# VectorE's gate of a pair one period later in its order, and low halves made by GpSimd from the eleventh pair on

**Trace summary.** One profiled execution on the slowest core, in us unless ns is written; L12 is line 12 of the kernel. 1 busy time (PEld: TensorE's weight loads), 2 busy tenths in 40 slices (PEclk: granted clock), 3 DMA queues, 4 the chain that ended last, 5 costly groups with the idle time before them and its releaser, 6 DMA issues. The chain is left out here.

```text
span 516.3 us, 15451 instructions; the slowest of 8 cores (506.5 to 516.3 us)
## 1 busy us (share of the span) xinstructions
PE 438.3 (85%) x5951; PEld 252.4 (49%) x5951; DVE 373.1 (72%) x896; ACT 357.0 (69%) x662; POOL 324.6 (63%) x363
## 2 busy tenths in 40 slices
PE   1468798989989999998764998999999889877996
PEld 1132355555545555555442566667777554322331
DVE  5914698988978988889667778687465668666663
ACT  3344577878877878777325988999987579666553
POOL 0123488887888877787537888999986000850655
PEclk9955799999999999999889899998899979999999
DMA  4154655565556566653003010111000000000000
GB/s 117 41 114 133 202 158 177 175 160 170 147 127 162 139 151 171 181 136 101 23 1 92 23 48 27 54 40 48 30 1 2 0 1 1 2 0 0 1 20 23
DMA packets 33414, 41.29 MB, mean 80 GB/s; under 512 B 4483, under 2 KB 26395, under 8 KB 33340
## 3 DMA queue, kind: packets, MB, share of 16 engines
q1 hardware_dynamic: 26428, 34.00, 23.0%
q10 hardware_dynamic: 6912, 6.29, 5.3%
HBM read 31.37 MB, written 8.91 MB: 78 GB/s over the span
## 5 line engine op out<-in xcount | busy, mean ns | idle before, releaser
L533 DVE TENSOR_REDUCE mx<-P 128x16 bf16<-128x1024 f32 x64 | 77.5, 1212 | 28.4 <-PE P L268 26.2
L912 POOL TENSOR_TENSOR HL<-HS,HH 128x512 f16<-128x512 f32 x72 | 82.9, 1161 | 12.3 <-ACT HH L857 11.3
L472 POOL TENSOR_TENSOR zh<-ES 128x512 f32<-128x512 f32 x64 | 81.7, 1277 | 11.7 <-ACT ES L407 11.5
L407 ACT ACTIVATE ES<-P 128x1024 f32<-128x1024 f32 x64 | 65.4, 1022 | 10.9 <-PE P L278 10.7
L855 ACT ACTIVATE HS<-P,WR 128x512 f32<-128x512 f32 x72 | 50.4, 700 | 10.3 <-PE P L740 9.7
L481 POOL TENSOR_TENSOR VV<-v,rz 128x256 f32<-128x256 f32 x64 | 39.7, 620 | 26.9 <-DVE rz L545 20.0
L460 POOL TENSOR_TENSOR x<-xg,x 128x512 f16<-128x512 f32 x16 | 18.6, 1163 | 55.5 <-ACT x L354 49.5
L763 PE MATMUL P<-WH,HH 128*128 128x128 f16 x288 | 52.9, 222 | 0.0
L763 PE MATMUL P<-WH,HL 128*128 128x128 f16 x288 | 52.9, 222 | 0.0
L763 PE MATMUL P<-WL,HH 128*128 128x128 f16 x288 | 52.9, 222 | 0.0
L268 PE MATMUL P<-QM,KS 96*64 96x256 f16 x512 | 42.9, 292 | 10.8 <-DMA QM<-qk_scratch 8.9
(11 more groups left out here) (357 smaller groups left out, 1347.4 us busy)
## 6 DMA issues: line engine op xcount, KB each, us to landing
qk_scratch<-qk SPq DMA_DIRECT2D x32, 256.0 KB, 4.1
QM<-qk_scratch SPq DMA_DIRECT2D x192, 32.0 KB
KS<-qk_scratch ACTq DMA_DIRECT2D x48, 128.0 KB
WR<-in_experts SPq DMA_DIRECT2D x9, 514.5 KB, 3.8
xg<-in_xT SPq DMA_DIRECT2D x16, 256.0 KB, 4.8
cg<-in_ctxT SPq DMA_DIRECT2D x16, 256.0 KB, 5.0
WR<-in_experts SPq DMA_DIRECT2D x8, 384.0 KB, 4.1
X<-in_xT SPq DMA_DIRECT2D x1, 512.0 KB, 6.4
```

The costliest lines, as they stand in the source:

```text
L407: nc.scalar.activation(ES[:, n % ERING], s, ACT.Exp, scale=DH ** -0.5 / WSCALE ** 2).then_inc(exped, 1)
L472: nc.gpsimd.tensor_tensor(zh[:, n % ZRING], e[:, :, 0:L // 2], e[:, :, L // 2:L], ALU.add).then_inc(halved, 1)
L533: nc.vector.tensor_reduce(mx[:, n % 2], S[n % 2].rearrange("p u (h l) -> p (u h) l", l=L), AX.X, ALU.max).then_inc(maxed, 1)
L912: nc.gpsimd.tensor_tensor(HL[:, n % 2, c], HS[:, n % 2, c], HH[:, n % 2, c], ALU.subtract).then_inc(low_done, 1)
```

**Starting point.**

| | us |
|---|---|
| median of 3 runs | 515.55 (512.39 to 520.7) |
| profiled execution | 518.05 |
| its span (slowest core, core 5) | 516.3 |
| spans of the eight cores | 506.5 to 516.3 |
| TensorE busy | 438.3 (85%) |
| VectorE busy | 373.1 (72%) |
| ScalarE busy | 357.0 (69%) |
| GpSimd busy | 324.6 (63%) |
| ScalarE `high` (L1501), 32 in the group | 20.0, mean 627 ns |
| GpSimd `low` (L1562), 18 in the group | 20.5, mean 1156 ns |

**Computes.**

```python
scores = sigmoid(xf @ gate_weight.T)           # 32 experts, 6 chosen of each token
combine = zeros((T, E)).at[token, topk_idx].add(tw)
def expert_step(acc, inp):
    gu, dn, c = inp
    g = xf @ gu[:I].T                          # I = 64
    u = xf @ gu[I:].T
    o = silu(g) * u @ dn.T
    return acc + c[:, None] * o, None
sh = silu(xf @ shared_gate_w.T) * (xf @ shared_up_w.T)
out = routed + sh @ shared_down_w.T
```

**Modification.** In period n VectorE makes the gate of the pair whose `up` and silu lie in period n - 1, in place of the one of period n. TensorE's and ScalarE's order of `up` and silu stays. And `LOWS` is 10 in place of 14: the low halves of pairs 10 to 13 are made by GpSimd, and ScalarE's `widen` and VectorE's `low` of these four pairs are gone.

```diff
-        EARLY, LEAD, LOWS = 14, 16, 14
+        EARLY, LEAD, LOWS = 14, 16, 10
...
                 weight(n)
                 if 0 <= n - 1 < LOWS:
                     low(n - 1)
-                for m in up_in(n):
+                for m in up_in(n - 1):
                     gate(m)
                 if n == PAIRS + 3:
                     result(0)
```

**After the run.** New time over old: 0.9843, so faster.

The changed kernel takes 509.74 us as the median of 17 runs, against 516.96 us for the kernel before, likewise of 17. Its time is 0.9843 of the time before, with a 95% interval of 0.9819 to 0.9868. That is 8.1 us less (6.8 to 9.4).

A forecast was written before the change was run, and what follows sets the result against it. It took a VectorE-ScalarE ring to bound the first 14 periods, then TensorE; 8.9 us there plus 1 us of gaps less 1.5 us friction gave 8.4 us off, 507.2 us, with 502.5 to 511.5 us 8 times in 10.

The forecast's parts named there:

- The ring: Pairs 0 to 14: VectorE's gate, ahead of the next weight, waits 1.18 us for ScalarE's silu; 14 periods take 35.5 us.
- The way out of the ring: VectorE's gate one period later finds a silu a period old, so weight, high half, widened copy and next low run ahead.
- What binds afterwards: TensorE over the 14 periods: 0.32 + 0.75 us each and nine ups at 1.29 us, 26.6 us in all.
- The sum: Whole kernel, every core alike: 8.9 + 1 - 1.5 = 8.4 us off, to 507.2 us.
- 8.9 us for the 14 periods: From pair 0's weight to pair 14's: TensorE's 26.6 us in place of 35.5 us.
- 1 us for gaps behind them: Behind pair 14: another 1 us of TensorE's gaps counted as gain.
- friction: Periods without an up: 1.07 us on TensorE against widened copy 0.60 and low half 0.68 in one bank; costs 1.5 us.
- The low halves: Four later low halves on idle GpSimd: ScalarE and VectorE lose eight operations of 0.6 to 0.7 us; no separate gain stated.
- The strongest way to the other side: Later gate frees PSUM bank and silu buffer too late; up waits 0.6 us in all 18 periods, about 518 us.

**Why the prediction was right, and which of its terms was off.**

The main cause of the measured outcome is the gate's place in VectorE's order. With the gate moved one period later alone, and the low halves divided as before, the stage from the first weight to the start of the last result took 59.95 us, exactly as with the whole change, against 69.7 us before.

**The ring.** The prediction said that the first 14 periods were bound by a ring through two engines: the gate holds up the next weight on VectorE while it waits for a silu, and the silu stands on ScalarE behind a widened copy which itself waits for VectorE's low half. This was right. With only the silu put ahead of the widened copy, and the gate left where it was, the stage fell from 69.7 to 62.6 us. With a third of the up matmuls of the last 18 pairs left out of the kernel before, the 14 periods took 35.5 us as ever, also where TensorE, at its full clock, had 2.55 us less to do in 26.40 us; so its up matmuls were not what they waited for. The Trainium skill says in "PSUM — Partial Sum Buffer", section "Engine vs sequencer instructions", that the queues of ScalarE, VectorE and GpSimdE are strict FIFO. By that rule a waiting gate keeps back a weight that could run, and the trace agrees: gates with 1.18 us of idle time in front, and the weight right behind each.

**The way out of the ring.** The prediction said that the silu would be a period old when VectorE comes to the gate. That step was not so. The gate at 459.86 us found a silu that had ended only 0.13 us before, at 459.73 us. The gate does not wait because the low half now stands ahead of it (459.25 to 459.86 us) and covers the silu, which takes 0.58 us behind the widened copy. Behind weight 14 one gate, with no low half ahead of it, still waited 1.29 us for its silu (476.28 us), and TensorE had no gap there.

**What binds afterwards.** The prediction said TensorE, at 1.29 us for the up matmuls, 0.32 for the spread row and 0.75 for down. Right: after the change TensorE is busy in 24.50 of the 24.50 us up to weight 14. With a third of the up matmuls of the last 18 pairs left out of the changed kernel, the stage fell by another 6.6 us.

**The sum.** It was 8.9 us for the 14 periods, 1 us for gaps behind them, less 1.5 us of friction, 8.4 us in all, and 507.2 us as the time. The traces show 9.7 us in the stage. The first two terms cannot be read apart, since weight 14 now comes with less of TensorE's work done: it came 11.0 us earlier, and the stretch behind it grew by 1.2 us. Together they are 9.9 us, close to the 9.7. TensorE's gap behind weight 14 is seen in the kernel before, and is gone after the change:

```profile
480.35 0.38 PE L1399 MATMUL P<-f_hh,WFH 128*128 128x512 f16 x1 [0.96 <-ACT f_hh L1501]
```

The term that was mis-sized is the friction. It was to come from periods without an up, 1.07 us on TensorE, in which widened copy and low half, 0.60 and 0.68 us, follow each other in one bank. It measured nothing: TensorE has no gap in the 14 periods. VectorE does fall behind, and catches up (spread row and weight of pair 5, then of pair 9, core 1 after the change):

```profile
455.26 0.39 PE L1368 MATMUL P<-ct,rows_of 64*128 64x512 f16 x1
457.18 0.68 DVE L1762 TENSOR_TENSOR f_ac<-f_au,P 128x512 f32<-128x512 f32 x1
...
463.44 0.39 PE L1368 MATMUL P<-ct,rows_of 64*128 64x512 f16 x1
463.86 0.69 DVE L1762 TENSOR_TENSOR f_ac<-f_au,P 128x512 f32<-128x512 f32 x1 [0.33 <-PE P L1368]
```

The weight starts 1.92 us after its spread row for pair 5 and 0.42 us after it for pair 9. TensorE multiplies a pair with the down weights two periods after the pair's own, so it does not wait for this lag, and a period with an up, 2.36 us on TensorE, makes up for it.

That the 8.4 us of the sum lie so close to the 8.1 us measured is in part luck. The 1.5 us of friction, which did not occur, stand in it where the whole kernel gained 1.6 us less than the stage.

**The low halves.** The prediction listed the eight operations taken off ScalarE and VectorE beside the gate, without a price. Their worth in the stage is zero within the change. With these four low halves given to GpSimd alone, and the gate in its old place, the stage is 66.8 us, shorter by 2.9 us, and the whole kernel takes 0.993 (0.989 to 0.998) of the time before. Both parts act on the same ring, so their gains don't add.

**The strongest way to the other side**, a gate so late that the up matmuls wait for its PSUM bank and silu buffer, did not come about. TensorE's matmuls have no such wait in the 14 periods, nor in the 23.9 us behind them.

**The whole kernel against the stage.** The comparison gives 8.1 us (6.8 to 9.4), the stage 9.7 us on every core. The difference is small, and no run isolates it. The metric is the slowest of eight cores, and the first weight of a core starts anywhere from 433.6 to 443.4 us in the one profile of before. That scatter comes ahead of the stage, and whether it explains the difference was not shown. With the gate moved alone the whole kernel took 0.980 (0.972 to 0.989) of the time before, and with the whole change 0.984 (0.982 to 0.987). The intervals overlap and the stages are equal, so no difference between the two is shown.

**What to carry to other kernels.**

Where an instruction waits for another engine and the one behind it in its own queue is what that engine needs next, the two orders form a ring whose length is a sum of latencies, whatever the busy shares say (no engine was over 80% busy in the 14 periods): moving the consumer one period later cut 4.55 us for two pairs down to TensorE's 3.44 us, and moving its producer forward instead brought 7.1 of the 9.7 us. The Trainium skill, in "Perfetto Trace Analysis", section "Optimization Strategy", advises to find the gaps on the engine that one optimizes for, with what each waits for, and to make that start sooner or end faster. The trace agrees: the gates' wait for their silus, 11.7 us in nine waits before weight 14, held the gain. Gains on one ring don't add, so measure each part alone, and price friction by the mean of a few periods where the queues can run ahead.

**What was not expected of the hardware.**

In the kernel before with a third of the up matmuls of the last 18 pairs left out, the granted TensorE clock fell in the first 14 periods, to a mean of 0.86 to 0.95 on the eight cores. The windows of core 7:

```profile
442.50:478.00 35.50, 28.65 (x94) 8.55 (x94) 22.78 (x37) 21.46 (x37) 14.95 (x13) 0.86 0.00 0
...
448.00:453.00 5.00, 4.60 (x11) 1.02 (x10) 3.33 (x6) 3.16 (x6) 5.00 (x5) 0.51 0.01 3
```

From 448 to 453 us the clock was 0.51, its lower level of 1.2 GHz nearly throughout; shortly before, TensorE had sat idle for 1.48 us. No run isolates what made it fall. The matmuls of the timeline then begin 0.43 us apart and not 0.22:

```profile
446.54 0.37 PE L1368 MATMUL P<-ct,rows_of 64*128 64x512 f16 x1 [1.48 <-DVE f_ac L1763]
...
450.70 0.63 PE L1400 MATMUL P<-f_hh,WFL 128*128 128x512 f16 x1
451.13 0.63 PE L1400 MATMUL P<-f_hl,WFH 128*128 128x512 f16 x1
...
455.72 0.38 PE L1400 MATMUL P<-f_hh,WFL 128*128 128x512 f16 x1
455.94 0.38 PE L1400 MATMUL P<-f_hl,WFH 128*128 128x512 f16 x1
```

And yet the 14 periods took 35.5 us on every core, as with the clock at 1.00. The ring left room even for matmuls at half speed. It also shows that a busy share can mislead: with 94 matmuls recorded in place of 113, TensorE's busy time in these periods stayed at 28.65 us against 28.26.
